# Entry of a fused two-layer kernel: one token part or two

**Profiler page.** One profiled execution on the slowest core, in us unless ns is written; L12 is line 12 of the kernel. 1 busy time (PEld: TensorE's weight loads), 2 busy tenths in 40 slices (PEclk: granted clock), 3 DMA queues, 4 the chain that ended last, 5 costly groups with the idle time before them and its releaser, 6 DMA issues.

```text
span 441.3 us, 8850 instructions
## 1 busy us (share of the span) xinstructions
PE 392.1 (89%) x3494; PEld 324.5 (74%) x3494; DVE 333.6 (76%) x728; ACT 203.6 (46%) x351; POOL 195.9 (44%) x201
## 2 busy tenths in 40 slices
PE   6988988888978999897788489999899899999996
PEld 3665766677956888775567468998688788878985
DVE  5579888889974666479999799996577978745435
ACT  3346565656743343351421445444734554644521
POOL 2024233335424677840664487873317434850220
PEclk9898989899998999999999689999999999999999
DMA  8501111101144325010000000004000000000001
GB/s 307 223 26 42 52 49 44 45 1 44 28 170 174 117 96 122 17 42 1 0 2 0 0 1 0 3 1 168 0 2 1 1 1 0 1 0 1 2 1 48
DMA packets 6519, 20.24 MB, mean 46 GB/s; under 512 B 968, under 2 KB 1224, under 8 KB 6224
## 3 DMA queue, kind: packets, MB, share of 16 engines
q1 hardware_dynamic: 6480, 19.70, 12.8%
HBM read 19.13 MB, written 0.56 MB: 45 GB/s over the span
## 4 chain that ended last, share of the span: by engine, by line
PE 45%; DVE 33%; POOL 8%; issue 7%; ACT 5%; DMA 1%; DVEq 0%; POOLq 0%; ACTq 0%
PE ps L1416 9%; PE ps L197 6%; PE ps L198 5%; PE ps L191 4%; PE ps L1116 4%; PE ps L193 4%; PE ps L192 4%; DVE den L1545 2%; DVE qB L1621 2%; POOL stg L338 2%; POOL rs L326 2%; DVE prob L1539 2%; PE ps L1238 2%; DVE mx L1537 1%; POOL qbd L443 1%
## 5 line engine op out<-in xcount | busy, mean ns | idle before, releaser
L1416 PEld LDWEIGHTS ps<-q1s,hid 128*128 128x128 f32 (+1 forms) x512 | 63.8, 190 | 9.1 <-issue 4.5
L1416 PE MATMUL ps<-q1s,hid 128*128 128x128 f32 (+1 forms) x512 | 66.4, 277 | 1.3 <-DVE hid L2039 1.3
L2052 DVE SCALAR_TENSOR_TENSOR hid<-ps,msc,act 128x512 f32<-128x512 f32 x56 | 41.8, 749 | 30.6 <-PE ps L1416 24.5
L854 ACT ACTIVATE act<-ps,msc 128x512 f32<-128x512 f32 x56 | 38.2, 687 | 53.6 <-PE ps L198 51.8
L197 PE MATMUL ps<-xh,w13T 128*128 128x512 f32 x112 | 49.2, 439 | 3.7 <-ACT act L854 1.3
L198 PE MATMUL ps<-xl,w13T 128*128 128x512 f32 x112 | 44.1, 394 | 0.0
L332 POOL TENSOR_TENSOR prob<-prob,rden 128x512 f32<-128x512 f32 x24 | 24.7, 1043 | 41.0 <-DVE rden L1547 41.0
L503 POOL TENSOR_TENSOR room<-room,hid 128x512 f32<-128x512 f32 x14 | 17.9, 1275 | 54.3 <-DVE hid L2039 54.2
L389 POOL TENSOR_TENSOR hid<-hid,room 128x512 f32<-128x512 f32 x22 | 29.7, 1356 | 21.8 <-DVE hid L1717 10.5
L546 ACT ACTIVATE prob<-prob 128x512 f32<-128x512 f32 x26 | 16.3, 626 | 40.8 <-DVE prob L1934 23.1
L1717 DVE TENSOR_TENSOR hid<-act,ps 128x512 f32<-128x512 f32 x22 | 15.1, 686 | 22.3 <-ACT act L694 17.5
(11 more groups left out here) (263 smaller groups left out, 1049.2 us busy)
## 6 DMA issues: line engine op xcount, KB each, us to landing
room<-gates_dram SPq DMA_DIRECT2D x10, 512.0 KB, 4.7
stg<-wm_dram SPq DMA_DIRECT2D x8, 448.0 KB, 4.0
wst<-w_dram SPq DMA_DIRECT2D x8, 257.0 KB, 3.1
st<-wm_dram SPq DMA_DIRECT2D x4, 448.0 KB, 4.6
st<-wl_dram SPq DMA_DIRECT2D x1, 1280.0 KB, 9.4
room<-gu_dram SPq DMA_DIRECT2D x1, 1152.0 KB, 5.2
cT<-ctx_dram SPq DMA_DIRECT2D x2, 512.0 KB, 6.2
room<-d_dram SPq DMA_DIRECT2D x1, 704.0 KB, 6.4
```

The costliest lines, as they stand in the source:

```text
L854: nc.scalar.activation(act[:, c, :], bank(c), ACT.Silu, scale=msc[:, g:g + 1]).then_inc(s["m_act"], 1)
L1416: ins = T.matmul(ps[:, 6 + c, P * t:P * t + P], hid[r, c, P * t:P * t + P], w2T[r, m, :], start=(m == lo and t == 0), stop=(m == hi), skip ...
L2052: V.scalar_tensor_tensor(hid[:, c, :], bank(2 + c), msc[:, g:g + 1], act[:, c, :], ALU.mult, ALU.mult).then_inc(s["m_up"], 1)
```

**Old kernel.**

| | before |
|---|---|
| median of 3 runs | 442.11 us (439.64 to 442.84) |
| the profiled execution's own time | 443.07 us |
| its span | 441.3 us |
| TensorE matmul busy | 392.1 us (89%) |
| VectorE busy | 333.6 us (76%) |
| ScalarE busy | 203.6 us (46%) |
| GpSimd busy | 195.9 us (44%) |
| mean granted clock | 0.969 |

**Computes.**

```python
x = x + tanh(g_xattn[0]) * xattn0(layernorm(x), ctx, ctx, Wq, bq, Wk, bk, Wv, bv, Wo, bo)
# in xattn0, 16 heads of 64:
qh = (q @ Wq.T + bq).reshape(b, s, H, HD).transpose(0, 2, 1, 3)
kh = (k @ Wk.T + bk).reshape(b, s, H, HD).transpose(0, 2, 1, 3)
scores = einsum('bhqd,bhkd->bhqk', qh, kh) / sqrt(HD)   # causal, softmax, then @ vh
```

**Patch.** The input comes in two transfers with a semaphore each, and the first weight tile is asked for ahead of the context. The statistics of each half wait for its own transfer. On ScalarE the context's high part is written in two halves after the token split, and the gate weights and the tanh after the query copies. On VectorE the low part of the weights and of the first token half come first, then two casts, then the second token half, then the context's low part in halves. TensorE transposes the halves one by one with one filler matmul after each (22 before them instead of 20; the 8 behind them are gone), projects the queries of half `c` once `xl_ready` has reached `c + 1`, and the keys of half `c` once `lo_set` has reached `c + 1`.

```diff
--- before.py
+++ after.py
...
@@ -240,11 +240,13 @@
 
         @block.sync
         def _(sp):
-            sp.dma_start(x_tok[:], x_d).then_inc(s["x_in"], 16)
+            for c in range(2):
+                h = slice(4 * c, 4 * c + 4)
+                sp.dma_start(x_tok[:, h, :], x_d[:, h, :]).then_inc(s[f"x_in{c}"], 16)
             sp.dma_start(cst[:], cst_d).then_inc(s["cst_in"], 16)
+            sp.dma_start(wst[:, 0], w0_d[0]).then_inc(s["w0_in0"], 16)
             sp.dma_start(cT[:], ctx_d).then_inc(s["ctx_in"], 16)
             sp.dma_start(vec[:], vec_d).then_inc(s["vec_in"], 16)
-            sp.dma_start(wst[:, 0], w0_d[0]).then_inc(s["w0_in0"], 16)
             sp.dma_start(wst[:, 1], w0_d[1]).then_inc(s["w0_in1"], 16)
             sp.dma_start(stg[:, 0], wm_d[0]).then_inc(s["m_in0"], 16)
             sp.dma_start(stg[:, 1], wm_d[1]).then_inc(s["m_in1"], 16)
@@ -266,7 +268,7 @@
                 sp.wait_ge(s["m_clip"], n - 1)
                 sp.dma_start(stg[:, n % 2], wm_d[n]).then_inc(s[f"m_in{n % 2}"], 16)
 
-            sp.wait_ge(s["lo_set"], 1)
+            sp.wait_ge(s["lo_set"], 2)
             sp.dma_start(cT[:], ctx2_d).then_inc(s["ctx_in"], 16)
             for j in range(HP0 - 2):
                 columns(j, j % 2)
@@ -527,11 +529,6 @@
 
         @block.scalar
         def _(sc):
-            sc.wait_ge(s["ctx_in"], 16)
-            nc.scalar.activation(ch[:], cT[:], ACT.Copy).then_inc(s["hi_set"], 1)
-            sc.wait_ge(s["vec_in"], 16)
-            nc.scalar.activation(gate_part(wg[:], 0), gate_w, ACT.Copy).then_inc(s["hi_set"], 1)
-            nc.scalar.activation(tg[:], vec[:, V_GX:V_GX + 4], ACT.Tanh).then_inc(s["tanh_done"], 1)
             sc.wait_ge(s["w0_in0"], 16)
             nc.scalar.activation(w_h[:, 0:2 * P], wst[:, 0, 0:2 * P], ACT.Copy).then_inc(s["a_w_h"], 1)
 
@@ -574,9 +571,16 @@
                                      bias=wst[:, slot, 4 * P + 1:4 * P + 2]).then_inc(s["a_act"], 1)
 
             turn_hi(0)
+            sc.wait_ge(s["ctx_in"], 16)
+            for c in range(2):
+                o = slice(512 * c, 512 * c + 512)
+                nc.scalar.activation(ch[:, o], cT[:, o], ACT.Copy).then_inc(s["hi_set"], 1)
             sc.wait_ge(s["pool_set"], 1)
             queries_in(1, 0, 0)
             queries_in(2, 1, 0)
+            sc.wait_ge(s["vec_in"], 16)
+            nc.scalar.activation(gate_part(wg[:], 0), gate_w, ACT.Copy).then_inc(s["hi_set"], 1)
+            nc.scalar.activation(tg[:], vec[:, V_GX:V_GX + 4], ACT.Tanh).then_inc(s["tanh_done"], 1)
             keys_in(3, 0, 2)
 
             def m_round(n):
@@ -892,19 +896,21 @@
             def q_and_k_first():
                 for n, (w0, a_h, a_l) in enumerate(((0, xh, xl), (P, ch, cl))):
                     for c in range(2):
+                        if n == 0:
+                            pe.wait_ge(s["xl_ready"], c + 1)
                         if n == 1:
-
+                            pe.wait_ge(s["lo_set"], c + 1)
                             pe.wait_ge(s["a_act"], c + 1)
                         project(2 + c, w0, a_h, a_l, c).then_inc(s["a_proj"], 1)
 
             pe.wait_ge(s["still_set"], 1)
-            keep_busy(7, 20)
+            keep_busy(7, 22)
             pe.wait_ge(s["cst_in"], 16)
-            turn_norm(0)
-            keep_busy(7, 8)
-            pe.wait_ge(s["lo_set"], 2)
+            turn_norm(0, (0,))
+            keep_busy(7, 1)
+            turn_norm(0, (1,))
+            keep_busy(7, 1)
             pe.wait_ge(s["a_w_l"], 1)
-            pe.wait_ge(s["xl_ready"], 2)
             q_and_k_first()
 
             def scores(n, lhs, rhs, mask, nb, w, in_place=None):
@@ -1004,6 +1010,7 @@
                     turn_probs(j, (c,))
 
             pe.wait_ge(s["dve_set"], 1)
+            pe.wait_ge(s["lo_set"], 3)
             pair_step(0, FIRST)
 
 
@@ -1458,8 +1465,6 @@
                 ins.then_inc(s["dve_step"], 1)
                 dve.wait_ge(s["dve_step"], steps[0])
 
-            dve.wait_ge(s["x_in"], 16)
-
             def norm_stats(c, src, rms, pre=None):
 
                 if pre is not None:
@@ -1503,16 +1508,17 @@
                     V.scalar_tensor_tensor(xl[:, o], bank(4 + c), 1.0 if gain is None else gain,
                                            xh[:, o].bitcast(F32), ALU.mult, ALU.subtract).then_inc(s["xl_ready"], 1)
 
-            norm(0, x_tok, nrm, False)
-            dve.wait_ge(s["cst_in"], 16)
-            V.tensor_copy(idb[:], ident)
-            V.tensor_copy(caub[:], cst[:, C_CAU:C_CAU + S])
-            V.tensor_copy(blkb[:], cst[:, C_BLK:C_BLK + P]).then_inc(s["dve_set"], 1)
-            dve.wait_ge(s["hi_set"], 1)
-            V.tensor_tensor(cl[:], cT[:], ch[:].bitcast(F32), ALU.subtract).then_inc(s["lo_set"], 1)
-            dve.wait_ge(s["hi_set"], 2)
-            V.tensor_tensor(gate_part(wg[:], 1), gate_w, gate_part(wg[:].bitcast(F32), 0),
-                            ALU.subtract).then_inc(s["lo_set"], 1)
+            for c in range(2):
+                dve.wait_ge(s[f"x_in{c}"], 16)
+                norm_stats(c, x_tok, False)
+            for c in range(2):
+                norm_apply(0, c, x_tok, nrm, False)
+
+            def gate_lo():
+
+                dve.wait_ge(s["hi_set"], 3)
+                V.tensor_tensor(gate_part(wg[:], 1), gate_w, gate_part(wg[:].bitcast(F32), 0),
+                                ALU.subtract).then_inc(s["lo_set"], 1)
 
             def w_lo(n, slot, cols):
                 dve.wait_ge(s["a_w_h"], n)
@@ -1525,7 +1531,17 @@
                                 ALU.add).then_inc(s["a_dve"], 1)
 
             w_lo(1, 0, slice(0, 2 * P))
-            turn_lo(0)
+            turn_lo(0, halves=(0,))
+            dve.wait_ge(s["cst_in"], 16)
+            V.tensor_copy(idb[:], ident)
+            V.tensor_copy(caub[:], cst[:, C_CAU:C_CAU + S])
+            turn_lo(0, halves=(1,))
+            for c in range(2):
+                o = slice(512 * c, 512 * c + 512)
+                dve.wait_ge(s["hi_set"], c + 1)
+                V.tensor_tensor(cl[:, o], cT[:, o], ch[:, o].bitcast(F32), ALU.subtract).then_inc(s["lo_set"], 1)
+            V.tensor_copy(blkb[:], cst[:, C_BLK:C_BLK + P]).then_inc(s["dve_set"], 1)
+            gate_lo()
             keys_in(4, 0, 3)
 
             def softmax_in(n, nb, w):
...
```

More of the change, by code:

```diff
@@ L171, in build @@
         s = {n: sem(n) for n in (
-            "cst_in", "vec_in", "x_in", "ctx_in", "wo0_in", "w0_in0", "w0_in1", "gu_first", "gu_in", "d_in", "wx_in", "wl_in",
+            "cst_in", "vec_in", "x_in0", "x_in1", "ctx_in", "wo0_in", "w0_in0", "w0_in1", "gu_first", "gu_in", "d_in", "wx_in", "wl_in",
             "m_in0", "m_in1", "m_in8", "m_in9", "m_in10", "m_in11", "scr_in", "stored",
@@ L1145, in _ @@
             expert_step(M0 - 1, (M0 - 1) % 4, False, True)
-            pe.wait_ge(s["lo_set"], 3)
+            pe.wait_ge(s["lo_set"], 4)
             pe.wait_ge(s["ctx_lo"], 1)
@@ L1782, in _ @@
                 if m == M0 - 1:
-                    dve.wait_ge(s["hi_set"], 3)
+                    dve.wait_ge(s["hi_set"], 4)
                     V.tensor_tensor(wx_l, wx_st[:], wx_h.bitcast(F32), ALU.subtract).then_inc(s["lo_set"], 1)
```

**Estimate beforehand.** The entry chain ending with VectorE's copy of the second key half (18.04 us) was taken as the bound. About 3 us sooner, less about 1 us for the clock, taken as 2.2 us net: 439.9 us, range 437.5 to 442.4.

**Effect.** The kernel now needs 0.66% less time.

The changed kernel takes 438.49 us (median, 437.12 to 440.21) against 441.85 us before (439.61 to 443.36), 20 runs each. The ratio is 0.9934 with a 95% interval of 0.9919 to 0.995, so 2.2 to 3.6 us are gone, 3.36 us by the medians. The profiled execution took 439.06 us with a span of 437.2 us, at a mean granted clock of 0.980.

The account below looks back on a forecast made before the run.

Parts of the forecast that it names:

- The larger part is VectorE's order: Entry, VectorE: moving the context split (1.22 us) behind the token split was to bring most of the 2.8 us at the queries.
- Where the old queries waited: Entry before the change: context split and both token halves' split were said to hold the queries until 13.2 us.
- Entry at full clock: With TensorE at full rate, queries were to start near 10.4 us, last key copy done near 15 us, 3 us sooner.
- What it expected ScalarE to give back: ScalarE makes both context halves (1.06 us before) ahead of its query copies, losing some of the 2.8 us won at the queries.
- The term that was mis-sized: the clock: Projections may run at half rate with two filler matmuls where eight stood, returning about 1 us of the 3.
- The fear itself: With fewer fillers behind the transposes, TensorE's clock may fall to 1.2 GHz in the projections, costing about 1 us.
- the transposes follow the input: Start of entry: with two input transfers, statistics, normalised halves and first transposes all come about 0.8 us sooner.
- The way to a loss: Projections all at 1.2 GHz, later waits absorb the rest, a shifted clock dip costs more: 442.9 us; slower by over 1%: 0.02.

**Why the prediction was right, and where its steps missed.**

The kernel went from 441.85 to 438.49 us; 439.9 was predicted, with a range of 437.5 to 442.4. The sign and the place of the gain were right: 2.2 us were forecast and 3.36 came. Not every step held, and that the total came so near is in part luck, as its errors had opposite signs.

**Main cause.** The entry ends sooner because TensorE starts the queries of the first heads sooner, at 10.62 instead of 13.77 us. Two things had held them, one behind the other: VectorE split the context and then both token halves ahead of them, done at 13.09 us, and eight filler matmuls stood between the transposes and the queries, done at 13.77 us. Taking away one leaves the other. With the new order of the splits alone (each half of the queries waiting for its own half, one input transfer, old fillers) the fillers held the queries until 12.22 us and the kernel took 440.40 us, against 441.64 us for the kernel before beside it. With the new fillers alone the splits held them until 13.03 us and it took 442.23 us, no gain. With both it took 439.59 us, and with the input in two transfers on top 438.49 us. VectorE's copy of the second key half, which ends the entry and for which all head scores wait, came at 18.04 us before and at 14.91 us after, 3.13 us sooner, beside 3.36 us by the medians. It came at 16.26 us with the order alone, 18.42 us with the fillers alone and 15.40 us with both.

**How much is whose.** Put in one after the other, no one part makes up most of the gain. The runs can be compared at the same mean granted clock, which leaves out how often the clock dipped. At 0.979 or 0.980 the kernel before took 440.70 to 441.35 us (9 runs), the fillers alone 441.04 to 441.14 us (3), the order alone 440.23 to 440.75 us (5), order and fillers 439.57 to 439.75 us (4), and the whole change, timed apart from these beside a kernel before at 441.85 us, 438.00 to 439.06 us (11). By the medians of these runs the order alone gives 0.8 us, the fillers on top of it 0.7 and the two transfers on top 0.8, 2.3 us together. The other 1 us of the 3.36 goes with the clock: its mean over the runs was 0.976 before and 0.979 after. Where in the kernel that difference lies, no run shows.

**The parts do not add.** With two transfers and new fillers but the old split order the copy ended at 15.85 us (440.63 us), so the order put in last is worth 0.94 us at the copy and 2.1 us by the medians. Put on top of the fillers alone it is worth 3.02 us there, 1.1 of them clock: it also ends a wait of TensorE from 10.68 to 13.03 us, behind which the clock stood at 0.50. The 1.78 us of the order put in first hold 0.5 us of clock, too. The eight fillers took 3.10 us at 0.50 in the profile before and 1.73 us at 1.00 with the order alone, though nothing the order changes lies ahead of them on TensorE; at full clock the splits would have held the queries until 13.23 us. "The larger part is VectorE's order" thus depends on what is already in place: on top of the fillers it holds, put in first the order gives no more than the other parts.

**Where the old queries waited.** The prediction let the splits hold the queries until 13.2 us. The splits end there, but in the chain of the kernel before the eight fillers, slowed by the 0.50 clock, held TensorE until 13.77 us. So 3.15 us were won at the queries and not 2.8.

**Entry at full clock.** The prediction had the first projection near 10.4 us and the copy done near 15 us. They came at 10.62 and 14.91 us. What it expected ScalarE to give back did not come: the two halves of the context's high part run from 10.30 to 11.44 us, and ScalarE then still waits 0.23 us for the first projection before it copies the queries at 11.67 us. From the start of the first projection to the end of the key copy the new entry takes 4.29 us, the old one, reckoned from 13.77 us in its chain, 4.27 us. Everything won at the queries was kept.

**The term that was mis-sized: the clock.** Of the 3 us the prediction gave about 1 back for projections at half rate (that leaves 2; it wrote 2.2). In the profile of the changed kernel the granted clock read 1.00 from 6 to 16 us, so the return was nil and the gain 3.13 us. The fear itself was sound: with the same fillers but the old order the clock stood at 0.50 from 14 to 16 us, and the first projection to the key copy took 5.39 us instead of 4.29, so some 1.1 us would have been lost had the clock fallen here. The profiles suggest why it did not: TensorE waited 0.64 us ahead of the first projection, against 2.35 us in that run. In the kernel before it had waited 1.74 us for the transposes, and the clock was at 0.50 from 11 to 14 us; in the changed kernel the fillers reach up to the transposes. The Trainium skill, TensorE: Matmul & The Clock Gate, section "What's actually happening", has it that the throttled state is the default and that "activity releases the throttle"; these entries agree.

**The step that failed: the transposes follow the input.** The prediction let statistics, normalised halves and first transposes all come about 0.8 us sooner. The statistics came 1.31 us sooner (3.50 against 4.81 us), but the first transposes only 0.34 us sooner by the two timelines (8.52 against 8.86 us; the chain has them at 8.68 us). VectorE had the first half normalised near 7.5 us; the 22 filler matmuls ran until 8.68 us and hid the rest. With 14 fillers instead the transposes started at 7.55 us and the copy ended at 14.34 us, though the kernel took 438.58 us, no less. Hence the small worth of the two transfers at the copy: putting the input back into one cost 0.49 us there, with the kernel at 439.59 us.

**The way to a loss** (half rate all through, later waits absorbing the gain) did not come about. From the copy to the first expert weights' transfer the work took 98.91 to 98.93 us in five of the six variants run, whatever their entry, and up to 101.29 us in the other profiles. From there to the end it took 322.0 us before and 322.1 us after, so no later wait took back what was won at the copy. In the variants it took 322.3 to 323.6 us, with other dips of the clock.

**What to carry to other kernels.**

When two engines prepare operands for a third, sort each engine's list by which consumer starts first, and wait for the part that is read, not for the whole: here that was worth 0.9 to 3.0 us of entry in single profiles, by what else was in place. Look for everything that holds the consumer, as taking away one of two waits shows only what the other leaves. Filler matmuls have to be counted in time: 22 of them took 7.0 to 7.8 us here, sat on the chain themselves and hid part of the gain of an earlier transfer, while too few leave a wait behind which the clock can fall, as with 14 of them and the input in one transfer. Judge such a change by a marker in the trace and by the median together: the runs of the kernel before alone span 439.61 to 443.36 us, more than the change. Look at the clock between the points compared, too, before a difference is credited to the edit.

**What the runs showed of the hardware.**

The same fillers take different times from one execution to the next: starting at 1.30 us, 14 of them took 4.81 us in one profile and 5.48 us in another, and 20 of them 5.82 and 7.17 us. These are profiles of different variants, but TensorE does the same in them up to there, and nothing it waits for comes in between. The Trainium skill, TensorE: Matmul & The Clock Gate, section "What's actually happening", says that the number of slow matmuls at the start varies from run to run of the same kernel; these profiles agree. The clock column does not show this stretch: in the changed kernel it reads 1.00 in every slice from the start, though up to 6.4 us the fillers' weight loads lie 0.43 us apart, the pace of the fillers before at 0.50.

Identical work behind the entry, up to the first expert weights' transfer, took 98.9 us in five of the experiments' profiles, 99.46 us in the one with 14 fillers and one transfer, 100.19 us in that of the changed kernel and 101.29 us in that of the kernel before. In the last two, one and three of the three 11 us stretches looked at had a mean clock of 0.84, where the run with one transfer alone, at 98.93 us, had none. The fillers-alone profile had none of that extra time either (98.91 us), with the old entry. So the dips come and go with the entry unchanged or changed, and the 1.1 us by which the two single profiles differ there is not credited to the change.

Splitting the input made its first half land at 3.5 to 3.7 us, against 4.6 to 4.9 us for the whole, and ScalarE started on the weight tile at 6.4 to 7.6 us instead of 8.84. That has two reasons: the tile was asked for ahead of the context (issued at 2.09 instead of 2.57 us, landed at 7.6 instead of 8.5 us), and the context's high part, the gate weights and the tanh, on which ScalarE was busy until 8.84 us, now stand behind it.
